# Second attention layer by whole rows: VectorE copies the scores to SBUF and takes their maximum in one pass, ScalarE takes one exponential per row

**Profile.** How to read it: one execution, slowest core, us unless ns; L and a number is a source line. 1 busy time by engine, 2 the same in 40 slices (tenths; PEclk the granted TensorE clock), 3 DMA queues, 4 the chain that set the end, 5 groups by cost and what they waited for, 6 DMA issues and landing times.

```text
span 907.1 us, 13693 instructions
## 1 busy us (share of the span) xinstructions
PE 813.0 (90%) x3255; PEld 344.4 (38%) x3255; DVE 818.4 (90%) x1161; ACT 795.6 (88%) x1868; POOL 185.9 (20%) x243
## 2 busy tenths in 40 slices
PE   5667999999976899999999999999999999999996
PEld 4556788778852222213122222212213122222212
DVE  6764999999986799999999999999999999999996
ACT  3883788777875799999999999999999999999996
POOL 4412554455442010110101101010110101101010
PEclk9997999999995555555555555555555555555555
DMA  6000113131314000000000000000000000000000
GB/s 169 1 1 1 28 27 48 26 61 26 48 35 84 8 5 12 0 12 7 4 12 0 12 7 4 7 4 12 0 12 7 4 12 0 12 7 4 12 0 6
DMA packets 45391, 16.69 MB, mean 18 GB/s; under 512 B 35383, under 2 KB 44988, under 8 KB 45244
## 3 DMA queue, kind: packets, MB, share of 16 engines
q1 hardware_dynamic: 45372, 16.47, 8.7%
HBM read 10.70 MB, written 5.77 MB: 18 GB/s over the span
## 4 chain that ended last, share of the span: by engine, by line
ACT 38%; issue 26%; PE 24%; DVE 7%; DMA 2%; SPq 1%; ACTq 1%; POOL 1%; DVEq 0%; POOLq 0%
ACT ps L578 24%; PE ps L1205 9%; ACT sp L560 9%; DVE lnm L855 5%; PE ps L1305 2%; PE ps L1182 2%; PE ps L1165 2%; PE ps L1153 2%; PE ps L1296 2%; PE ps L1289 1%; DMA xqf<-scr_k 1%; ACT pTs L475 1%; PE ps L1134 1%; ACT xkT L668 1%; PE ps L1197 1%
## 5 line engine op out<-in xcount | busy, mean ns | idle before, releaser
L855 DVE TENSOR_REDUCE lnm<-ps 128x1024 f32 (+1 forms) x512 | 587.1, 1214 | 29.1 <-PE ps L1205 24.9
L578 ACT ACTIVATE ps<-ps,lnm 128x1024 f32<-128x1024 f32 x512 | 556.9, 1088 | 26.3 <-DVE lnm L855 24.0
L1205 PE MATMUL ps<-kst,xnT 48*128 48x512 bf16 x768 | 411.4, 614 | 33.4 <-ACT ps L578 7.7
L1205 PEld LDWEIGHTS ps<-kst,xnT 48*128 48x128 bf16 x768 | 64.4, 108 | 390.9 <-ACT ps L578 347.6
L1205 PE MATMUL ps<-xqf,xnT 48*128 48x512 bf16 x256 | 161.3, 630 | 0.0
L444 POOL TENSOR_TENSOR fT<-fT,lnm 128x32 f32<-128x32 f32 x16 | 3.9, 246 | 490.0 <-ACT ps L578 490.0
L560 ACT ACTIVATE sp<-sp,z 128x128 f32<-128x128 f32 x256 | 99.0, 395 | 1.9 <-DVE z L834 1.7
L578 ACT ACTIVATION_READ_ACCUMULATOR ps<-ps,lnm (+1 forms) x512 | 99.5, 194 | 0.0
L405 POOL TENSOR_TENSOR sp<-sp,z 128x512 f32<-128x512 f32 x64 | 65.3, 1041 | 115.5 <-DVE z L843 115.5
L560 ACT ACTIVATION_READ_ACCUMULATOR sp<-sp,z 128x1 f32 x256 | 49.7, 194 | 0.0
L1134 PE MATMUL ps<-xqf,wqT 128*128 (+1 forms) x256 | 35.5, 296 | 10.8 <-POOL win L374 10.4
(11 more groups left out here) (160 smaller groups left out, 723.2 us busy)
## 6 DMA issues: line engine op xcount, KB each, us to landing
xnT<-scr_q SPq DMA_DIRECT2D x32, 96.0 KB, 2.2
scr_k<-parts SPq DMA_DIRECT2D x16, 96.0 KB, 1.9
scr_q<-parts SPq DMA_DIRECT2D x16, 96.0 KB, 1.9
kst<-scr_k SPq DMA_DIRECT2D x3, 384.0 KB
xs<-in_L_attn_x SPq DMA_DIRECT2D x4, 256.0 KB, 3.1
biasm<-in_alibi SPq DMA_DIRECT2D x1, 1024.0 KB, 5.6
scr_q<-parts SPq DMA_DIRECT2D x16, 64.0 KB, 1.7
out<-x SPq DMA_DIRECT2D x16, 64.0 KB, 1.6
```

The source lines that it names most:

```text
L578: act.activation(bank(b, 2), bank(b, 2), ACT.Exp, bias=col(lnm), accum_out=col(lz)).then_inc(l_slots, 1)
L855: dve.tensor_reduce(lnm[:, bass.ds(t, 1), i:i + 1].rearrange("p a b -> p (a b)"), bank(b, 2), AX.X, ALU.max, negate=True).then_inc(l_max, 1)
L1205: last = pe.matmul(ps[:, b + n, :], qst[0:ROWS, h, :], rhs, start=True, stop=True)
```

**Starting point.**

| what | value |
|---|---|
| median of three runs | 908.75 us |
| profiled execution (span) | 907.1 us |
| VectorE busy | 818.4 us (90%) |
| ScalarE busy | 795.6 us (88%) |
| TensorE matmul busy | 813.0 us (90%) |
| granted TensorE clock, 400 to 907 us | 0.50 |

**Task.**

```python
def _L1_attn_ref(x, w_in, b_in, w_out, b_out):
    scale = 1.0 / math.sqrt(d // h)
    x_proj = (x @ w_in.T + b_in).reshape(b, l, h, -1)
    q, k, v = jnp.split(x_proj, 3, axis=-1)
    att = jnp.einsum('blhd,bmhd->blmh', q, k) * scale
    att = jax.nn.softmax(att, axis=2)
    opt = jnp.einsum('blmh,blhd->blhd', att, v).reshape(b, l, d)
    return opt @ w_out.T + b_out
...
    h = jax.nn.relu(jnp.einsum('bnh,bhf->bnf', x, w1) + c1[:, None, :])
    out = jnp.einsum('bnf,bfh->bnh', h, w2) + c2[:, None, :]
```

**Change tried.** A head's 2,048 scores are one row. VectorE copies the row, negated, from PSUM to one of eight SBUF buffers (space that the first layer has left) and accumulates the minimum in the same operation. ScalarE takes one exponential of the whole row in SBUF; the PSUM buffer is free after VectorE's copy. PSUM is four units of two banks: a row takes two units, or it is made as two halves ("lo", "hi") where a side turn has shifted the units. The four side turns become two, A (hidden layer and replication) ahead of row 4 and C (feed-forward output and attention output) ahead of row 7, both for the tile before. The keys and queries are held twice, at partitions 0 to 47 and 64 to 111, and the matmuls of a row alternate between these strips. The combination of halves goes away. The loops of the second layer are unrolled. The eight early turns are the first halves of rows 0 to 7 of the first tile; their second halves follow when the last keys are in.

```diff
...
+UNITS = 4
 EARLY = 8
+HELD = 8
+SIDE_A, SIDE_C = 4, 7
+def turns(tiles):
+    out, u = [("lo", 0, h, h % 2) for h in range(EARLY)], 0
+    for t in range(tiles):
+        for h in range(H1):
+            if t and h in (SIDE_A, SIDE_C):
+                out.append(("A" if h == SIDE_A else "C", t - 1, h, u))
+                u = (u + 1) % UNITS
+            if t == 0 and h < EARLY:
+                parts = ("hi",)
+            elif u % 2:
+                parts = ("lo", "hi")
+            else:
+                parts = ("row",)
+            for part in parts:
+                out.append((part, t, h, u))
+                u = (u + (2 if part == "row" else 1)) % UNITS
+    return out + [("A", tiles - 1, H1, u), ("C", tiles - 1, H1, (u + 1) % UNITS)]
...
-        kst = sb("kst", [ROWS, 3, H1, QUART], BF16)
-        fT = sb("fT", [P, 6, NS * H1])
+        kst = sb("kst", [P, 2, H1, QUART], BF16)
+        rz = sb("rz", [P, H1])
         frep = sb("frep", [P, P])
-        lnm = sb("lnm", [P, T, NS * H1])
-        lz = sb("lz", [P, T, NS * H1])
+        lnm = sb("lnm", [P, T, H1])
+        lnh = sb("lnh", [P, T, H1])
+        lz = sb("lz", [P, T, H1])
...
+        strip = lambda n: slice(n * BLK, n * BLK + ROWS)
...
+        held = [qs[:].rearrange("p a b c -> p (a b c)"), biasm[:].rearrange("p a b c -> p (a b c)"),
+                sp[:, 0].rearrange("p a b -> p (a b)"), xqT, xfT, sp[:, 1].rearrange("p a b -> p (a b)"),
+                pTs[:].rearrange("p a b c -> p (a b c)"), yTs[:].rearrange("p a b c -> p (a b c)")]
...
+        TURNS = turns(T)
+        order = [i for i, turn in enumerate(TURNS) if turn[0] not in "AC"]
+        number = {i: n + 1 for n, i in enumerate(order)}
+        whole = {TURNS[i][1:3]: number[i] for i in order if TURNS[i][0] != "lo"}
+        half = {TURNS[i][1:3]: number[i] for i in order if TURNS[i][0] == "lo"}
+        units_of = lambda turn: (turn[3], turn[3] + 1) if turn[0] == "row" else (turn[3],)
+        row_of = lambda t, h: t * H1 + h
...
+                for n in (0, 1):
+                    sp_.dma_start(qst[strip(n), hs, :], qsrc[:, hs, tok(t)]).then_inc(q_in[g], 16)
...
-            sp_.wait_ge(q_done, T)
-            sp_.wait_ge(ffx_ready, T)
-            read_keys(NQ - 1, kst3[0:ROWS], kst_in[3])
+            read_keys(NQ - 1, kst_in[3])
...
+            def combine(t):
+                pool.wait_ge(l_exp, row_of(t + 1, 0))
+                power(rz[:], lz[:, t, :], 1, H1).then_inc(rz_done, 1)
+                pool.wait_ge(rz_done, t + 1)
+                if t:
+                    pool.wait_ge(a_done, t)
                 pool.tensor_tensor(frep[:].rearrange("p (d h) -> p d h", d=D1),
-                                   fT[:, 4:5, 0:H1].broadcast_to([P, D1, H1]),
-                                   fT[:, 5:6, 0:H1].broadcast_to([P, D1, H1]), ALU.mult).then_inc(comb, 1)
...
+            def exp_row(t, h):
+                act.wait_ge(l_copied, whole[t, h])
+                row = held[row_of(t, h) % HELD]
+                act.activation(row, row, ACT.Exp, scale=-1.0, bias=lnm[:, t, h:h + 1],
+                               accum_out=lz[:, t, h:h + 1]).then_inc(l_exp, 1)
...
+            def hidden(t):
+                act.wait_ge(a_done, t + 1)
+                if t:
+                    act.wait_ge(c_done, t)
+                b = 2 * next(turn[3] for turn in TURNS if turn[:2] == ("A", t))
+                for f in range(FC):
+                    last = act.activation(hT[:, f, :], ps[:, b, f * P:(f + 1) * P], ACT.Relu, bias=c1T[:, f:f + 1])
                 last.then_inc(h_ready, 1)
...
+            for t in range(T):
+                for h in range(H1):
+                    exp_row(t, h)
+                    if t and h == SIDE_A - 2:
+                        hidden(t - 1)
+            hidden(T - 1)
...
-            def max_half(t, turn, b):
-                h, c = turn
-                i = h * NS + c
-                dve.wait_ge(l_scores, t * NC + (HALVES.index(turn) + 1))
-                dve.tensor_reduce(lnm[:, bass.ds(t, 1), i:i + 1].rearrange("p a b -> p (a b)"),
-                                  bank(b, 2), AX.X, ALU.max, negate=True).then_inc(l_max, 1)
+            def copy_scores(i):
+                part, t, h, unit = TURNS[i]
+                row = held[row_of(t, h) % HELD]
+                dve.wait_ge(l_scores, number[i])
+                if part != "hi" and row_of(t, h) >= HELD:
+                    dve.wait_ge(l_exp, row_of(t, h) - HELD + 1)
+                if part == "hi":
+                    dve.wait_ge(l_copied, half[t, h])
+                if part == "row":
+                    dst, src = row, bank(2 * unit, 4)
+                elif part == "lo":
+                    dst, src = row[:, 0:S // 2], bank(2 * unit, 2)
+                else:
+                    dst, src = row[:, S // 2:S], bank(2 * unit, 2)
+                least = lnh if part == "lo" else lnm
+                dve.tensor_scalar(dst, src, -1.0, lnh[:, t, h:h + 1] if part == "hi" else None, ALU.mult, ALU.min,
+                                  accum_out=least[:, t, h:h + 1]).then_inc(l_copied, 1)
...
+            def unit_bank(what, t):
+                return 2 * next(turn[3] for turn in TURNS if turn[:2] == (what, t))
             def weigh(t):
-                dve.wait_ge(f_done, t + 1)
-                if later(t):
-                    dve.wait_ge(o_done, t)
-                dve.tensor_tensor(optT[:], vT[:, tok(t)], ps[:, 2 * (AT["A"] % BUFS) + 1, 0:P], ALU.mult
+                dve.wait_ge(a_done, t + 1)
+                if t:
+                    dve.wait_ge(c_done, t)
+                dve.tensor_tensor(optT[:], vT[:, tok(t)], ps[:, unit_bank("A", t) + 1, 0:P], ALU.mult
                                   ).then_inc(opt_ready, 1)
             def finish(t):
...
+                dve.wait_ge(c_done, t + 1)
+                if t == 0:
                     dve.wait_ge(biased, 2)
...
+                dve.tensor_tensor(x1[:, t, :], x1[:, t, :], ps[:, unit_bank("C", t), 0:C], ALU.add
+                                  ).then_inc(o_ready, 1)
+            for i in order[EARLY:]:
+                part, t, h, _ = TURNS[i]
+                copy_scores(i)
+                if t and part != "lo" and h == SIDE_A:
+                    weigh(t - 1)
+                if t and part != "lo" and h == SIDE_C:
+                    finish(t - 1)
+            dve.wait_ge(l_exp, row_of(T, 0))
...
-            def score_half(turn, b):
-                h, c = turn
-                for n in range(2):
-                    q = 2 * c + n
-                    rhs = kst[:, q, h, :] if q < 3 else kst3[0:ROWS, h, :]
-                    last = pe.matmul(ps[:, b + n, :], qst[0:ROWS, h, :], rhs, start=True, stop=True)
+            def score(i):
+                part, t, h, unit = TURNS[i]
+                chunks = {"lo": (0, 1), "hi": (2, 3), "row": (0, 1, 2, 3)}[part]
+                for k, q in enumerate(chunks):
+                    last = pe.matmul(ps[:, 2 * unit + k, :], qst[strip(q % 2), h, :], kst[strip(q % 2), q // 2, h, :],
+                                     start=True, stop=True)
                 last.then_inc(l_scores, 1)
...
+            def side_a(t, unit):
+                if t == 0:
+                    pe.wait_ge(exp_in, 64)
+                for f in range(FC):
+                    pe.matmul(ps[:, 2 * unit, f * P:(f + 1) * P], w1e[:, f:FF:FC], xn1T[:, tok(t)],
+                              start=True, stop=True)
+                pe.wait_ge(comb, t + 1)
+                pe.transpose(ps[:, 2 * unit + 1, 0:P], frep[:], ident[:]).then_inc(a_done, 1)
+            def side_c(t, unit):
+                pe.wait_ge(h_ready, t + 1)
+                for f in range(FC):
+                    pe.matmul(ps[:, 2 * unit, 0:C], hT[:, f, :], w2e[:, f, :], start=(f == 0), stop=False)
                 pe.wait_ge(opt_ready, t + 1)
...
+                pe.matmul(ps[:, 2 * unit, 0:C], optT[:], w_outT[:], start=False, stop=True).then_inc(c_done, 1)
+            def wait_free(i):
+                for unit in units_of(TURNS[i]):
+                    before = [j for j in range(i) if unit in units_of(TURNS[j])]
+                    if not before:
                         pe.wait_ge(pTa_copied, 2 * T)
                         pe.wait_ge(pTd_copied, 2 * T)
                         pe.wait_ge(gate_step, 2)
                         pe.wait_ge(rem_ready, T)
...
+                        continue
+                    what, t = TURNS[before[-1]][:2]
+                    if what == "A":
+                        pe.wait_ge(h_ready, t + 1)
+                        pe.wait_ge(opt_ready, t + 1)
+                    elif what == "C":
+                        pe.wait_ge(o_ready, t + 1)
+                    else:
+                        pe.wait_ge(l_copied, number[before[-1]])
+            for i in range(EARLY, len(TURNS)):
+                part, t, h, unit = TURNS[i]
+                wait_free(i)
+                if part == "A":
+                    side_a(t, unit)
```

(194 more changed lines are left out.)

4 lines of the change are left out of this document (removed).

**Effect.** New time over old: 1.0125, so slower.

The changed kernel takes 919.98 us (median of four runs, 919.5 to 920.2), the kernel before 908.38 us in the same comparison. The ratio is 1.0125, with a 95% interval of 1.0111 to 1.0139. The profiled execution has a span of 918.3 us, 11.2 more than before.

What follows compares the result with a forecast made beforehand. VectorE was taken to bound the second layer. Tiles saving about 15 us, start costs of 9 and 4, and some 2 us more saved at the tile end gave near 904 us, range 888 to 932.

Steps and rivals of the forecast that it cites:

- the tiles behind the first one: Second layer's 15 later tiles: 37.7 us each instead of 38.73, 1.0 saved per tile, about 15 us less.
- the start: Second layer's start: no second halves done when the last keys arrive, some 9 us; first side turn A waits perhaps 4.
- the end: Tile end needs no combination of halves: some 2 us saved.
- the cost of the copy: VectorE's copy with minimum costs no less per element: about 2.2 us for 2,048, against 2.26 for two maxima.
- the strips work together: TensorE's two strips run together, as 64-row matmuls suggest: 36.9 us for 512, against 35.9 for 256 full ones.
- The rival outcome: Strips run one after the other: waits at A, C and row 8 grow 2.8 us a tile; slower overall had 0.35.
- the wait for row 8: Row 8's scores wait until side turn C's PSUM unit is released after row 7's copy: about 1.2 us a tile.
- Side turn A was taken to fit beside the copy of row 3: Ahead of row 4: the prediction's sum includes no wait at side turn A in a usual tile.
- the split rows: Three rows per tile made as two halves: about 7.1 us of VectorE's 36.2 us a tile.
- The sum of a tile: VectorE's 36.2 us of work plus waits of about 1.2 at row 8 and 0.3 near C: 37.7 us.
- 0.3 us near C: Loss of 0.3 us a tile near side turn C, besides the wait at row 8.
- ScalarE as the bound: The prediction put ScalarE below VectorE's pace: at most 2.18 us a row plus four small hidden-layer steps; no chance given.

**Why the prediction was wrong.**

The prediction was 904 us, a little faster, with a range of 888 to 932. The time, 919.98 us, lies in the range, but on the other side of 908.38. By stretches, the tiles behind the first one were to save 15 us and lost 4.3, the start was to lose 13 and lost 5.0, and the end was to save 2 and lost 1.8. That the sum missed by 16 us only is luck: the start came out 8 us better than forecast and hid part of the miss in the tiles.

**The main cause.** VectorE sets the pace of the changed kernel, and the change leaves its work per score nearly as it was: a row of 2,048 costs 2.21 us as one copy with its minimum, against 2 x 1.13 us as two maxima. That saves 16 x 0.05 = 0.8 us in a tile of 38.73 us. The new order of turns takes more than that away. VectorE waits 0.87 us behind the merged side turn A and 1.18 us for the scores of row 8, and three rows of a tile are split and cost 2.57 us instead of 2.21. The kernel before had waits behind its side turns too, but shorter ones: in twelve tiles VectorE waited for scores for 12.3 us before and 23.5 after, while it was busy for 449.2 and 439.6. The tile became 39.07 us, 4.3 us over the fifteen; the other 6.8 us of the loss are the start and the end. That the two waits are on the path was shown by reordering alone: with C's result added before row 7 instead of behind it the kernel took 902.64 us, with row 4's first half made ahead of A 908.5 us, and with both 890.79 us, 29.2 us less than the change and 1.9% faster than the kernel before.

That VectorE alone set the pace of the kernel before, as the prediction had it, no run shows. In twelve of its tiles (464.65 us) VectorE was busy for 449.2 us and ScalarE for 450.8.

**Right: the cost of the copy.** It was put at about 2.2 us per row from the pitch of an accumulating operation on 128 elements and that of a 1,024-wide maximum. It measured 2.21. From 1.14 us for 1,024 (the pitch of a half with nothing to wait for) to 2.21 us for 2,048 is 1.04 ns per element. The Trainium skill (VectorE: DVE Perf Modes, section "Why PSUM operands drop a tier") says that an fp32 operand in PSUM holds VectorE to its slowest rate, 1x; the trace agrees, since the copy runs no faster per element than the reduction did.

**Right: the strips work together.** The four matmuls of a row take 1.04 us at the half clock (granted clock 0.50); in the kernel before four of 512 columns, without strips, took 1.88. The rival outcome, 940 us with the strips one after the other, did not come about. (Its 2.8 us a tile on 15 tiles would make 946 us, and either figure lies outside the stated range.) The Trainium skill (TensorEngine Tiling (Array Packing), "Performance Considerations") warns that tiling speeds up TensorE but not the emptying of PSUM. The runs agree: the four matmuls take 1.04 us instead of 1.88, VectorE's copy takes 2.21, and the kernel became slower.

**Right: the wait for row 8.** It was put at 1.2 us and measured 1.18; taking it away gave 17.3 us, 1.15 us in each of 15 tiles.

**Wrong: side turn A was taken to fit beside the copy of row 3.** This is the step that failed. The prediction's sum has no wait there in a usual tile and gives no reason for leaving it out. A's matmuls and its transpose last 2.45 us at the half clock, and with row 4's first half still to come behind them they are longer than the 2.21 us of a copy. In the kernel before, the four f32 passes of one such turn lasted 1.16 us, but that was half of the hidden layer; the merged turn has eight passes and 2.23 us. The wait of 0.87 us, with its gap 0.96, is 14 us in 15 tiles, the largest part of the 19 by which the tiles missed. With the order turned round 11.5 us of it came back; the rest stayed as a wait of 0.27 us.

**Wrong in size: the split rows.** They were put at 7.1 us for three and took 7.7, 9 us in 15 tiles. The second half waits for the first half's minimum: the first half costs 1.36 us so, and 1.14 when nothing waits on it. With that wait and the use of the first half's minimum taken out the kernel took 912.53 us, 7.5 less.

**The sum of a tile.** 16 rows at 2.21 us are 35.4; the splits add 1.07, the wait at A with its gap 0.96, the weighing 0.20, C's addition with the wait for row 8 1.46. That is 39.1 us, the measured period. The prediction had 37.7: without the 0.96, with 0.6 less for the splits, and with 0.3 us near C that didn't come.

**The start: right in kind, too large.** It was put at 13 us: nine for eight halves not done when the last keys come, four for a late first side turn A. By VectorE's timelines the first tile ends 5.0 us later than before. From the first product with the last keys to the end of that tile it took 27.98 us instead of 20.25, 7.7 more. The keys came 2.7 us sooner (295.7 against 298.4 us, and at 295.7 and 295.8 in two of the reordered kernels), which the prediction didn't expect; why was not tried. The first wait at A was 1.58 us, 0.7 more than a later one, not 4. With the eight second halves freed from the last keys the kernel took 911.24 us, 8.7 less.

**The end: wrong sign.** Two us were to be saved, as nothing is left to combine; 1.8 us were lost. The combination did save something: from the last score to the transpose of the replicated sums the changed kernel takes 2.8 us instead of 3.6, although the last exponential takes 2.0 instead of 1.09. But the four hidden-layer steps (1.14 us) and the merged C turn with its 2.05 us of matmuls now stand behind that transpose, and they used to run earlier.

**A rival that fell: ScalarE as the bound.** The chain that ended last gives ScalarE 56% and VectorE 12%. With half of every exponential left out ScalarE was busy 216 us less, and the kernel took 918.78 us, 1.2 less; in the chain VectorE then had 36% and ScalarE 13%. Where two engines go in step, as here, a chain followed back from the end can run along either.

**What to carry to other kernels.**

When side work is merged, add up its instructions anew and hold the sum against the time that the bounding engine needs for one unit of work: a turn that was shorter than that may be longer now, and with room for only two rows in PSUM, as here, the difference becomes idle time in every tile. Look also at when a buffer is given back in the consumer's program order: C's unit was held for one whole copy although its result had been ready before it. Before an engine is taken for the bound because of its share of a chain, take away half of its work and see whether the time moves.

**What the runs showed of the hardware that was not expected.**

The copy with its minimum, which also writes 1 MB per row to SBUF, cost VectorE no more than the maximum alone: 2.21 us against 2.26; the accumulator's read of 0.08 us runs beside the start of the next copy. One exponential of 2,048 in SBUF took 2.00 us, less than two of 1,024 in PSUM (1.09 each); whether the place or the length does it was not tried. An operation that waits for the one just ahead of it on VectorE lost 0.21 us (1.36 against 1.14 us). It is the wait that costs this: in the first tile, where the minima had long been there, second halves that take a minimum in follow each other each 1.21 us. And TensorE's granted clock, 0.50 in most of the second layer, was 1.00 for single stretches of it: with the wait inside split rows taken out, four matmuls took 0.61 us in such a stretch instead of 1.04. What lifts it there was not tried.
